# First attention: key stack in two fp32r products, reciprocals by way of DRAM, blank rows from the sync queue

## The chip, the cores and the metric

The kernel runs on one core of a Trainium2 chip. Its metric is the device time of one execution in microseconds (us), measured over several executions; the median of the three runs shown is 2788.42 us. The engines are TensorE (PE, with its weight loads apart as PEld), VectorE (DVE), ScalarE (ACT), GpSimd (POOL) and SyncE (SP, which here only issues transfers).

## What is computed

Four residual blocks follow one another: attention A with latent keys and values, a mixture of 32 experts, attention B, and the experts again. Only attention A is touched:

```python
c_q, c_kv = h @ W_DQ + b_DQ, h @ W_DKV + b_DKV        # 32 columns each
q = concat(c_q @ W_UQ + b_UQ, c_q @ W_QR + b_QR)      # 128 + 32 per head
k = concat(c_kv @ W_UK + b_UK, h @ W_KR + b_KR)       # 128 + 32 per head
attn = softmax(q @ k.T / sqrt(160))
o = (attn @ (c_kv @ W_UV + b_UV)) @ W_O + b_O
```

There are 8 batches of 512 tokens with 8 heads, so 64 items of one batch and head each, and everything is fp32.

## The kernel before

Three functions make attention A, each a block of its own that ends with a barrier of all engines.

`setup_a` loads the weights and folds them. For each head it makes `C.gt`, 65 rows by 128 columns, which takes the latent key (32 rows), the rotary key (32) and a row of ones (the bias) to the key stack of that head. PE starts when all loads have landed; after PE a few DVE copies end the block.

`prepare_a` goes through the 8 batches: norm, transposes, then the latents. ACT writes `kk` (65x512) out of PSUM with the bias, DVE copies it to `L.kk`, and DVE takes the batches in turn: in a slot it finishes one batch and norms the next but one.

`heads_a` runs the 64 items through a pipeline of slots. In slot u, PE makes the key stack of item u (`p_k`, one fp32 product), the scores of item u-1 in four tiles (`p_s`), and the row of negated maxima of item u-2 (`p_m`); the four heads of a group are also shifted and transposed (`p_t`), and weighted with the values (`p_o`) and with ones (`p_sum`, the sums of the softmax) a quarter per slot. Each engine has a fixed order in a slot, written out in its own `slot` function, and waits on semaphores. ACT splits the key stack (`khi`), DVE puts it together (`kst`). DVE takes the four maxima of an item, splits them in two parts (`maximum_parts`, L755 and L757), and only then can PE make `p_m` (L620). The scores tile t waits for the maximum of tile t-2.

For each group of four heads ACT copies `p_o` and `p_sum`; DVE then takes the reciprocals of all 128x512 sums, of which 32 partitions at a time hold the same numbers, in four parts of 128x128, one per slot (L734), and multiplies (L740). SP loads, per item, the 96 latent rows `cm` and, per batch, `kk`, `cmb` and `vt`. POOL fills a tile of blank rows and stores it 32 times to `expert_in` (one per two items, L558) and once to `token_rows` (L555), for the experts.

Of the kernel before, what the change touches and what calls it, by code (L numbers as in the profile page):

```python
# [22 lines left out]
ALU = mybir.AluOpType  # L23
# [12 lines left out]
KKW = DC + DR + 1  # L36
# [184 lines left out]
def setup_a(nc, keep, C, T):  # L221
# [5 lines left out]
    C.gt = keep.sb("gt", [KKW, HA, P])  # L227
# [3 lines left out]
    C.wkk = keep.sb("wkk", [P, DK, KKW])  # L231
    C.bias_c = keep.sb("bias_c", [P, 1])
    C.bias_kk = keep.sb("bias_kk", [KKW, 1])
    C.lo_c = keep.sb("lo_c", [P, 1])
    C.lo_k = keep.sb("lo_k", [P, 1])
    with ExitStack() as stack:
# [10 lines left out]
        sel = sp.sb("sel", [P, QT, KKW])  # L247
        puq, puk, puv = (sp.ps(x, [P, HA, DC + 1]) for x in ("puq", "puk", "puv"))
# [4 lines left out]
        loaded, turned, shaped, multiplied, one_row = (  # L253
            sp.sem(x) for x in ("loaded", "turned", "shaped", "multiplied", "one_row"))
# [5 lines left out]
        def _(eng):  # L260
# [27 lines left out]
        def _(eng):  # L288
# [9 lines left out]
            chain.did(eng.memset(C.wkk[:, :, DC + DR:KKW], 0.0))  # L298
            chain.did(eng.memset(C.bias_kk[DC + DR:KKW, :], 1.0))
# [25 lines left out]
            for i in range(2):  # L325
                eng.tensor_copy(C.gt[:, 4 * i:4 * i + 4, :], pgt[i][:]).then_inc(one_row, 1)
# [4 lines left out]
            eng.memset(C.gt[KKW - 1:KKW, :, ROW_M:ROW_M + 2], 1.0)  # L331

        @block.tensor
        def _(eng):
# [19 lines left out]
            ins.then_inc(multiplied, 1)  # L354

# [46 lines left out]
def prepare_a(nc, C, T, L):  # L402
# [3 lines left out]
    with ExitStack() as stack:  # L406
# [58 lines left out]
        def _(eng):  # L465
            with eng.Fori(0, B) as b:
# [48 lines left out]
def heads_a(nc, C, T, L):  # L515
# [4 lines left out]
    SHIFT, WEIGH, COPY, NORM = 5, 6, 6, 10  # L520
    with ExitStack() as stack:
        sp = Space(nc, stack, "ha")
        cmb = [sp.sb(f"cmb{i}", [KS, S], F32R) for i in range(2)]
        kk = [sp.sb(f"kk{i}", [KKW, S]) for i in range(2)]
        vt = [sp.sb(f"vt{i}", [P, QT, 2 * DC]) for i in range(2)]
        cm = [sp.sb(f"cm{i}", [KST, S], F32R) for i in range(RB)]
        kst = [sp.sb(f"kst{i}", [P, S], F32R) for i in range(RB)]
        khi = [sp.sb(f"khi{i}", [P, S], F32R) for i in range(2)]
# [3 lines left out]
        sums = [sp.sb(f"sums{i}", [P, S]) for i in range(2)]  # L532
# [18 lines left out]

        @block.gpsimd
        def _(eng):
            blank_rows(eng, blank, blank_ready)
            eng.dma_start(T["xs"][TOKENS:TOKENS + CAP, :].rearrange("(i p) d -> p i d", p=P), blank[:, :, 0:D]).then_inc(blank_stored, 16)  # L555
# [3 lines left out]
            eng.wait_ge(blank_stored, 16 * (E + 1))  # L559
# [9 lines left out]

        @block.sync  # L570
        def _(eng):
            def loads(turn):
                for p in range(R):
                    c, h = p // HA, p % HA
                    b = turn * 2 + c
                    if h == 0:
                        wait_apart(eng, C, k_psum, b * HA - HA)
                        eng.dma_start(kk[c][:], L.kk[:, b, :]).then_inc(kk_loaded[c], 16)
                        wait_apart(eng, C, s_psum, (b * HA - HA) * QT)
                        eng.dma_start(cmb[c][:].bitcast(F32), L.cm[:, b, :].bitcast(F32)).then_inc(cmb_loaded[c], 16)  # L580
                    if h == 2:
                        wait_apart(eng, C, ones_done, b * HA - HA)
                        eng.dma_start(vt[c][:], L.vt[:, b, :, :]).then_inc(vt_loaded[c], 16)
                    wait_apart(eng, C, t_psum, (turn * (R // FOUR) + p // FOUR) * 16 - 19 + h % FOUR)
                    eng.dma_start(cm[p % RB][0:ROW_KB, :].bitcast(F32), L.cm[0:ROW_KB, b, :].bitcast(F32)).then_inc(cm_loaded[p % RB], 16)
# [8 lines left out]
            for i in range(RB):  # L594
                eng.wait_ge(cm_loaded[i], NA // RB * 16)

        @block.tensor
        def _(eng):
            def key_stack(x):
# [4 lines left out]
                eng.matmul(p_k[:], C.gt[:, x.p % HA, :], kk[c][:], start=True, stop=True).then_inc(k_psum, 1)  # L604
# [26 lines left out]
            def weighted(x, t, out, columns, copied, done):  # L631
# [4 lines left out]
                for h in range(FOUR):  # L636
                    ins = eng.matmul(out[h * DC:(h + 1) * DC, :], vt[x.p // HA][:, t, columns], pt[t % 2][:, h, :],
# [3 lines left out]
            def slot(u, item):  # L641
# [14 lines left out]
                if to_weigh:  # L656
                    weighted(to_weigh, w, p_o, slice(0, DC), o_copied, values_done)
# [4 lines left out]
                if to_weigh:  # L662
                    weighted(to_weigh, w, p_sum, slice(DC, 2 * DC), sums_ready, ones_done)
# [5 lines left out]
            pipeline(eng, NA, R, NORM + FOUR - 1, slot)  # L669

        @block.scalar
        def _(eng):
            def key_high(x):
                eng.wait_ge(k_psum, x.n + 1)
                wait(eng, kst_ready, x.n - 1)
                eng.activation(khi[x.p % 2][:], p_k[:], ACT.Copy).then_inc(khi_ready, 1)
# [14 lines left out]
            def copied(x):  # L691
# [5 lines left out]
                eng.activation(sums[i][:], p_sum[:], ACT.Copy).then_inc(sums_ready, 1)  # L697

            def slot(u, item):
                to_shift, t = stepped(item, u, SHIFT)  # L700
                to_copy, w = stepped(item, u, COPY)
                if to_shift:
                    exponential(to_shift, t, 0)
                if x := item(0):
                    key_high(x)
# [5 lines left out]
                if to_copy and w == QT - 1:  # L711
                    copied(to_copy)
# [1126 lines left out]
```

## Time and profile before

| | |
|---|---|
| median of three runs | 2788.42 us (2786.96 to 2797.18) |
| the profiled execution | 2798.21 us, of which span 2796.6 us |
| PE busy | 2417.8 us, 86% of the span |
| DVE, ACT, POOL busy | 56%, 48%, 46% |
| mean granted clock of PE | 0.93 of full speed |
| the three functions in the span | 7.5 to 498.0 us |

A row of the timeline gives the start, the busy time, the engine, the line, the operation, its output and inputs with shapes, and in square brackets how long the engine sat idle before it and which work released it. Where several instructions stand in one row (x4), the time runs to the end of the last. Starts of matmuls are those of the records; their ends are modelled, since matmuls overlap.

### The profile page before, as it was taken

How to read it: one execution, taken by the hardware profiler on the slowest of the kernel's cores; microseconds unless marked ns; L12 is line 12 of the kernel's file. 1: busy time of each engine (PE TensorE's matmuls, PEld its weight loads, DVE VectorE, ACT ScalarE, POOL GpSimd, SP SyncE). 2: the span in 40 equal slices, each digit the busy share in tenths (PEclk: the TensorE clock that was granted, in tenths of full speed). 3: DMA queues.
4: the chain of work that ended last, by engine and by line, in shares of the span. 5: the costliest groups of instructions: out<-in, count | busy, mean ns of one | idle time of the engine just before them, and what ended most of it. 6: DMA issues, size and time to landing. Idle time of an engine off the chain costs nothing. (4 is left out here: it accounts for less than half of the span.)

```text
span 2796.6 us, 49157 instructions
## 1 busy us (share of the span) xinstructions
PE 2417.8 (86%) x15468; PEld 1784.4 (64%) x15468; DVE 1554.6 (56%) x3654; ACT 1338.6 (48%) x3213; POOL 1283.9 (46%) x1353
## 2 busy tenths in 40 slices
PE   4799999688499999389999999999888884999993
PEld 2343333455499999366666666666566654999993
DVE  3678887566255555256665665655534452555551
ACT  1367777122255555246655565656501112565551
POOL 0100000377378888523333333333314463878885
PEclk8789999888799999689999999999989987999996
DMA  3123332243478787521111111111134434787775
GB/s 91 61 83 118 122 109 99 84 147 123 149 167 181 163 180 170 97 72 52 56 49 45 56 52 46 52 55 53 62 138 143 143 108 146 165 182 161 175 168 101
DMA packets 214983, 309.34 MB, mean 111 GB/s; under 512 B 19646, under 2 KB 170130, under 8 KB 214680
## 3 DMA queue, kind: packets, MB, share of 16 engines
q1 hardware_dynamic: 144872, 177.44, 20.3%
q0 software_dynamic: 69808, 127.64, 20.2%
q10 hardware_dynamic: 128, 2.10, 0.2%
q8 instruction: 90, 1.47, 0.2%
q14 instruction: 85, 0.70, 0.1%
HBM read 133.84 MB, written 157.19 MB: 104 GB/s over the span
## 5 line engine op out<-in xcount | busy, mean ns | idle before, releaser
L1532 POOL TENSOR_SCALAR hb_pr<-hb_pr,hb_rec 128x128 f32<-128x128 f32 (+3 forms) x512 | 262.5, 529 | 429.0 <-DVE hb_rec L1724 428.9
L1675 ACT ACTIVATE hb_pr<-hb_p_s,hb_nmax 128x128 f32<-128x128 f32 (+3 forms) x512 | 265.0, 524 | 222.6 <-DVE hb_nmax L1720 222.6
L1380 POOL DMA_INDIRECT token_rows<-ea_y,ea_token x160 | 262.9, 1643 | 89.7 <-issue 49.8
L1380 POOL DMA_INDIRECT token_rows<-eb_y,eb_token x160 | 260.0, 1625 | 89.0 <-issue 49.7
L1720 DVE TENSOR_REDUCE hb_nmax<-hb_p_s 128x2 f32<-128x256 f32 (+3 forms) x256 | 204.5, 820 | 12.4 <-PE hb_p_s L1598 6.2
L1611 PE MATMUL hb_p_t<-k_ident,hb_pr 128*128 128x128 f32 x1280 | 178.1, 278 | 28.2 <-POOL hb_pr L1532 20.7
L751 DVE TENSOR_REDUCE ha_nmax<-ha_p_s 128x1 f32<-128x512 f32 x256 | 174.9, 690 | 47.2 <-PE ha_p_s L613 40.3
L689 ACT ACTIVATE ha_pt<-ha_p_t 128x512 f32<-128x512 f32 x256 | 146.5, 598 | 85.8 <-PE ha_p_t L629 83.8
L1611 PEld LDWEIGHTS hb_p_t<-k_ident,hb_pr 128*128 128x128 f32 x1280 | 140.4, 141 | 70.5 <-issue 31.4
L558 POOL DMA_DIRECT2D expert_in<-ha_blank x32 | 28.1, 877 | 332.8 <-ACT ha_pt L689 322.2
L941 POOL DMA_INDIRECT expert_in<-mb_h,mb_index x128 | 127.4, 995 | 55.5 <-issue 37.2
L1623 PE MATMUL hb_p_o<-hb_pt,hb_v 128*64 128x512 f32 (+3 forms) x1024 | 151.9, 439 | 0.8 <-ACT hb_pt L1693 0.8
L941 POOL DMA_INDIRECT expert_in<-ma_h,ma_index x128 | 126.3, 987 | 55.0 <-issue 37.5
L629 PE MATMUL ha_p_t<-ha_cm,ha_kst 100*128 100x512 f32 x256 | 143.8, 564 | 3.5 <-ACT ha_pt L689 3.5
L629 PEld LDWEIGHTS ha_p_t<-ha_cm,ha_kst 100*128 100x128 f32 x256 | 48.7, 191 | 127.5 <-issue 62.1
L1318 DVE TENSOR_TENSOR eb_hid<-eb_act,eb_p 128x320 f32<-128x320 f32 x128 | 62.1, 485 | 121.4 <-ACT eb_act L1255 121.3
L1318 DVE TENSOR_TENSOR ea_hid<-ea_act,ea_p 128x320 f32<-128x320 f32 x128 | 62.1, 485 | 120.4 <-ACT ea_act L1255 120.1
L1178 PE MATMUL ea_p<-ea_xt_hi,ea_w_hi 128*128 128x320 f32 x512 | 120.3, 316 | 4.9 <-DVE ea_w_lo L1334 4.9
L1178 PE MATMUL eb_p<-eb_xt_hi,eb_w_hi 128*128 128x320 f32 x512 | 120.3, 316 | 4.9 <-DVE eb_w_lo L1334 4.9
L1623 PEld LDWEIGHTS hb_p_o<-hb_pt,hb_v 128*64 128x64 f32 x1024 | 68.0, 136 | 80.2 <-issue 69.6
L1040 PE MATMUL mb_p_y<-mb_wo_t,mb_oT 128*128 128x256 f32 x512 | 114.7, 383 | 4.1 <-DVE mb_wo_t L967 2.7
L1178 PE MATMUL eb_p<-eb_xt_hi,eb_w_lo 128*128 128x320 f32 x512 | 117.2, 310 | 0.0
(387 smaller groups left out, 6582.3 us busy)
## 6 DMA issues: line engine op xcount, KB each, us to landing
ea_w<-in_L_ffn_w SPq DMA_DIRECT2D x96, 256.0 KB
eb_w<-in_L_ffn_w SPq DMA_DIRECT2D x96, 256.0 KB
expert_in<-ha_blank POOLq DMA_DIRECT2D x32, 722.5 KB, 4.7
ea_xin<-expert_in SPq DMA_DIRECT2D x32, 722.5 KB
expert_in<-hb_blank POOLq DMA_DIRECT2D x32, 722.5 KB, 4.8
eb_xin<-expert_in SPq DMA_DIRECT2D x32, 722.5 KB
heads_b_out<-hb_o SPq DMA_DIRECT2D x64, 256.0 KB, 2.0
mb_oT<-heads_b_out SPq DMA_DIRECT2D x8, 2048.0 KB, 12.9
```

The source lines that it names most:

```text
L629: eng.matmul(p_t[h % 2][:], kst[i][0:KST, t * P:(t + 1) * P], cm[i][:], start=True, stop=True).then_inc(t_psum, 1)
L689: eng.activation(pt[t % 2][:, h, :], p_t[h % 2][:], ACT.Exp, scale=SCALE_A).then_inc(exp_done, 1)
L751: eng.tensor_reduce(nmax[x.p % RK][:, t:t + 1], p_s[t % 2][:], AX, ALU.max, negate=True).then_inc(max_done, 1)
L941: eng.indirect_dma_start(T["xe"], bass.IndirectOffsetOnAxis(ap=M.index[x.p][:, t, k:k + 1], axis=0), h2[x.p][:, t, :], None, bounds_check= ...
L1178: ins = eng.matmul(out, left(a, k), right(b, k), start=(n == 0), stop=(n == len(steps) - 1))
L1318: eng.tensor_tensor(hid[:, m, c * CHUNK:(c + 1) * CHUNK], act[q % 2][:], p_3[q % 2][:, 0:CHUNK], ALU.mult).then_inc(hid_ready, 1)
L1380: eng.indirect_dma_start(T["xs"], bass.IndirectOffsetOnAxis(ap=token[x.p][:, i:i + 1], axis=0), y[x.p % 2][:, i, :], None, bounds_check=TO ...
L1532: ins = eng.tensor_scalar(pr[x.p % 2][:, h, part], pr[x.p % 2][:, h, part], rec[:, t, h:h + 1], 1.0, ALU.mult, ALU.mult)
L1611: ins = eng.transpose(p_t[:, h, at * P:(at + 1) * P], pr[x.p % 2][:, h, OFF[t] + s * P:OFF[t] + (s + 1) * P], C.ident[:])
L1623: ins = eng.matmul(p_o[h * DB:(h + 1) * DB, s * P:S], v[x.p // 4 % 2][:, s, at:at + DB], pt[x.p % 2][:, h, s, s * P:S], start=(s == 0), st ...
L1675: ins = eng.activation(pr[x.p % 2][:, h, part], p_s[t % 2][:, h, 0:(t + 1) * P], ACT.Exp, bias=nmax[:, t, h:h + 1], accum_out=sums[:, t, h ...
L1720: eng.tensor_reduce(nmax[:, t, :], p_s[t % 2][:, :, 0:(t + 1) * P], AX, ALU.max, negate=True).then_inc(max_done, 1)
```

## The change

The key stack becomes two fp32r products that add up in PSUM: `C.gt` is split in a high part and the rest, `kk` is held as 128 rows (the high part on 64, the rest on 64), and `gt_high` takes all 128 rows, `gt_low` the upper 64. The bias is no row of the product any more: `setup_a` works it out per head (`bias_k`), ACT adds it to the lower part and DVE to the sum. `setup_a` gets four loads more, and DVE the split after PE. In `prepare_a` ACT makes one pass more (`khi`), for which DVE waits, and DVE's copy becomes an operation with two inputs. The sums of a group go as 4x512 to DRAM, come back as 128x16, and after one short reciprocal go to DRAM and back spread over 128x512; SP issues the transfers and waits between them. The 33 blank stores move from POOL's queue to SP's, the one to `token_rows` ahead of the first `kk`.

```diff
-            load(C.wkk[:, :, 0:DC], T["W_DKV"].rearrange("(k p) n -> p k n", p=P))
-            load(C.wkk[:, :, DC:DC + DR], T["W_KR"].rearrange("(k p) n -> p k n", p=P))
-            load(C.bias_kk[0:DC, :], column("b_DKV"))
-            load(C.bias_kk[DC:DC + DR, :], column("b_KR"))
+            for a in (0, KD):
+                load(C.wkk[:, :, a:a + DC], T["W_DKV"].rearrange("(k p) n -> p k n", p=P))
+                load(C.wkk[:, :, a + DC:a + KD], T["W_KR"].rearrange("(k p) n -> p k n", p=P))
+                load(C.bias_kk[a:a + DC, :], column("b_DKV"))
+                load(C.bias_kk[a + DC:a + KD, :], column("b_KR"))
...
-            eng.memset(C.gt[KKW - 1:KKW, :, ROW_M:ROW_M + 2], 1.0)
+            eng.memset(gt[KD:KKW, :, ROW_M:ROW_M + 2], 1.0).then_inc(one_row, 1)
+            eng.tensor_copy(C.gt_high[0:KD, :, :], gt[0:KD, :, :]).then_inc(one_row, 1)
+            eng.wait_ge(one_row, 4)
+            eng.tensor_copy(C.gt_high[KD:P, :, :], C.gt_high[0:KD, :, :].bitcast(F32))
+            eng.tensor_tensor(C.gt_low[:], gt[0:KD, :, :], C.gt_high[0:KD, :, :].bitcast(F32), ALU.subtract)
+            eng.wait_ge(bias_psum, 1)
+            eng.tensor_copy(C.bias_k[:], pqr[:, 0, 0:HA]).then_inc(one_row, 1)
+            eng.wait_ge(one_row, 5)
+            eng.tensor_scalar(C.bias_k_lo[:], C.bias_k[:], C.lo_k[:, 0:1], None, ALU.mult)
...
-                    eng.wait_ge(kk_ready, x.n + 1)
-                    eng.tensor_scalar(L.kk[:, x.n, :], kk[:], 1.0, None, ALU.mult)
+                    eng.wait_ge(kk_high, x.n + 1)
+                    eng.scalar_tensor_tensor(L.kk[:, x.n, :], khi[:].bitcast(F32), C.lo_kk[:, 0:1], kk[:], ALU.mult, ALU.add)
...
+                eng.wait_ge(kk_ready, b + 1)
+                eng.activation(khi[:], kk[:], ACT.Copy).then_inc(kk_high, 1)
...
-    SHIFT, WEIGH, COPY, NORM = 5, 6, 6, 10
+    SHIFT, WEIGH = 5, 6
+    COPY, FETCH, INVERT, SPREAD, NORM = 9, 10, 11, 12, 14
...
-            with eng.Fori(0, E) as e:
-                wait_apart(eng, C, exp_done, e * (NA // E) * QT)
-                eng.dma_start(T["xe"].rearrange("(e i p) d -> e p i d", i=CT, p=P)[e], blank[:]).then_inc(blank_stored, 16)
...
+            eng.wait_ge(blank_ready, 2)
+            eng.dma_start(T["xs"][TOKENS:TOKENS + CAP, :].rearrange("(i p) d -> p i d", p=P), blank[:, :, 0:D]).then_inc(blank_stored, 16)
...
+            def fetched(x):
+                wait_apart(eng, C, sums_ready, four(x) + 1)
+                eng.dma_start(T["sums"][four(x)], sums[0:P:DC, :]).then_inc(sums_stored, 16)
+                wait_apart(eng, C, sums_stored, four(x) * 16 + 16)
+                wait_apart(eng, C, rec_done, four(x))
+                wait_apart(eng, C, recs_stored, four(x) * 16)
+                eng.dma_start(rec[:], T["sums"].rearrange("f h (r c) -> f (h r) c", r=DC)[four(x)]).then_inc(sums_fetched, 16)
+
+            def spread_over(x):
+                wait_apart(eng, C, rec_done, four(x) + 1)
+                eng.dma_start(T["recs"].rearrange("f h (r c) -> f (h r) c", r=DC)[four(x)], rec[:]).then_inc(recs_stored, 16)
+                wait_apart(eng, C, recs_stored, four(x) * 16 + 16)
+                wait_apart(eng, C, u_done, four(x))
+                for h in range(FOUR):
+                    eng.dma_start(spread[h * DC:(h + 1) * DC, :], T["recs"][four(x), h:h + 1, :].to_broadcast([DC, S])).then_inc(recs_spread, 16)
+
+            def slot(u, item):
+                if x := item(0):
+                    loads(x)
+                    if x.p % 2 == 0:
+                        eng.dma_start(T["xe"].rearrange("(e i p) d -> e p i d", i=CT, p=P)[x.turn * (R // 2) + x.p // 2], blank[:]).then_inc(blank_stored, 16)
+                if (x := item(FETCH)) and u % FOUR == FETCH % FOUR:
+                    fetched(x)
+                if (x := item(SPREAD)) and u % FOUR == SPREAD % FOUR:
+                    spread_over(x)
...
-                eng.matmul(p_k[:], C.gt[:, x.p % HA, :], kk[c][:], start=True, stop=True).then_inc(k_psum, 1)
+                eng.matmul(p_k[:], C.gt_high[:, x.p % HA, :], kk[c][:], start=True, stop=False)
+                eng.matmul(p_k[:], C.gt_low[:, x.p % HA, :], kk[c][0:KD, :], start=False, stop=True).then_inc(k_psum, 1)
...
-                eng.activation(khi[x.p % 2][:], p_k[:], ACT.Copy).then_inc(khi_ready, 1)
+                eng.activation(klo[:], p_k[:], ACT.Identity, scale=C.lo_k[:, 0:1], bias=C.bias_k_lo[:, x.p % HA:x.p % HA + 1]).then_inc(klo_ready, 1)
...
+                wait(eng, sums_stored, four(x) * 16)
+                eng.activation(sums[:], p_sum[:], ACT.Copy).then_inc(sums_ready, 1)
...
-                eng.reciprocal(part_sums, part_sums).then_inc(rec_done, 1)
+            def reciprocals(x):
+                wait_apart(eng, C, sums_fetched, four(x) * 16 + 16)
+                eng.reciprocal(rec[:], rec[:]).then_inc(rec_done, 1)
...
-                eng.wait_ge(rec_done, four(x) * QT + QT)
-                eng.tensor_tensor(L.ut[:, x.turn * 2 + x.p // HA, i, :], o[i][:], sums[i][:], ALU.mult).then_inc(u_done, 1)
+                wait_apart(eng, C, recs_spread, four(x) * 64 + 64)
+                eng.tensor_tensor(L.ut[:, x.turn * 2 + x.p // HA, i, :], o[i][:], spread[:], ALU.mult).then_inc(u_done, 1)
...
-                eng.scalar_tensor_tensor(kst[x.p % RB][:], khi[x.p % 2][:].bitcast(F32), C.lo_k[:, 0:1], p_k[:],
-                                         ALU.mult, ALU.add).then_inc(kst_ready, 1)
+                eng.scalar_tensor_tensor(kst[x.p % RB][:], p_k[:], C.bias_k[:, x.p % HA:x.p % HA + 1], klo[:].bitcast(F32),
+                                         ALU.add, ALU.add).then_inc(kst_ready, 1)
```

On PE a slot of `heads_a` begins with the key stack; this is the stretch from the last scores of an item to the maxima `p_m`, before:

```order
L613 MATMUL ha_p_s<-ha_kst,ha_cmb 128x512
L604 MATMUL ha_p_k<-ha_kk,a_gt 128x512
L629 MATMUL ha_p_t<-ha_cm,ha_kst 128x512
L613 MATMUL ha_p_s<-ha_kst,ha_cmb 128x512
L620 MATMUL ha_p_m<-k_identr,ha_mrow 128x128
```

and after:

```order
L651 MATMUL ha_p_k<-ha_kk,a_gt_high 128x512
L652 MATMUL ha_p_k<-ha_kk,a_gt_low 128x512
L677 MATMUL ha_p_t<-ha_cm,ha_kst 128x512
L661 MATMUL ha_p_s<-ha_kst,ha_cmb 128x512
L668 MATMUL ha_p_m<-k_identr,ha_mrow 128x128
L677 MATMUL ha_p_t<-ha_cm,ha_kst 128x512
```

One row became two, and `p_m` stands in the same place behind them. On SP the loads of the first 16 items stood alone; these are the first 8:

```order
L578 DMA ha_kk<-l_kk 65x512
L580 DMA ha_cmb<-l_cm 98x512
L585 DMA ha_cm<-l_cm 96x512 x2
L583 DMA ha_vt<-l_vt 128x256
L585 DMA ha_cm<-l_cm 96x512 x6
```

Now each group of four heads brings two blank stores, each with a store of the group's numbers behind it (items 10 to 14):

```order
L627 DMA expert_in<-ha_blank 128x5x289
L609 DMA head_sums<-ha_sums 4x512
L613 DMA ha_rec<-head_sums 128x16
L605 DMA ha_cm<-l_cm 96x512 x2
L627 DMA expert_in<-ha_blank 128x5x289
L617 DMA head_reciprocals<-ha_rec 128x16
L621 DMA ha_spread<-head_reciprocals 32x512 x4
L605 DMA ha_cm<-l_cm 96x512 x2
```

SP waits for `head_sums` and for `head_reciprocals` to land before it issues the next row.

## Rows read from the trace of the kernel before

**Rows 1.** A stretch: length, busy PE, PEld, DVE, ACT, POOL; clock, DMA, GB/s.

```profile
164.70:293.50 128.80, 128.80 (x650) 49.98 (x650) 111.59 (x195) 97.37 (x229) 10.49 (x12) 1.00 0.36 118
```

**Rows 2.** Waits from 170 to 290 us: who waits for whom, us, times, longest.

```profile
PEld ha_p_m L620 <- DVE ha_mrow L757: 6.6, 22, 0.3
```

**Rows 3.** Timeline of one slot of heads_a, PE and DVE.

```profile
304.80 0.40 PE L613 MATMUL ha_p_s<-ha_kst,ha_cmb 98*128 98x512 f32 x1
...
305.04 1.02 PE L604 MATMUL ha_p_k<-ha_kk,a_gt 65*128 65x512 f32 x2
...
305.24 0.69 DVE L751 TENSOR_REDUCE ha_nmax<-ha_p_s 128x1 f32<-128x512 f32 x1
...
306.13 0.40 PE L613 MATMUL ha_p_s<-ha_kst,ha_cmb 98*128 98x512 f32 x1
...
306.39 0.19 PEld L620 LDWEIGHTS ha_p_m<-k_identr,ha_mrow 128*128 128x128 f32 x1 [0.30 <-DVE ha_mrow L757]
...
310.18 0.39 PE L613 MATMUL ha_p_s<-ha_kst,ha_cmb 98*128 98x512 f32 x1
```

**Rows 4.** Timeline behind the last key stack, PE and DVE.

```profile
466.62 0.40 PE L613 MATMUL ha_p_s<-ha_kst,ha_cmb 98*128 98x512 f32 x1
...
466.86 0.40 PE L629 MATMUL ha_p_t<-ha_cm,ha_kst 100*128 100x512 f32 x1
...
467.06 0.69 DVE L751 TENSOR_REDUCE ha_nmax<-ha_p_s 128x1 f32<-128x512 f32 x1
...
468.21 0.33 PE L620 MATMUL ha_p_m<-k_identr,ha_mrow 128*128 128x128 f32 x1 [0.72 <-DVE ha_mrow L757]
```

**Rows 5.** The view of rows 1, instructions on p_k alone (no POOL column).

```profile
122.70:159.40 36.70, 14.40 (x15) 3.90 (x16) 5.18 (x7) 4.17 (x7) 0.52 0.31 97
```

**Rows 6.** Timeline of one of the first slots of heads_a.

```profile
130.81 2.08 PE L604 MATMUL ha_p_k<-ha_kk,a_gt 65*128 65x512 f32 x2
...
133.35 1.33 DVE L751 TENSOR_REDUCE ha_nmax<-ha_p_s 128x1 f32<-128x512 f32 x2 [0.99 <-PE ha_p_s L613]
...
135.39 2.08 PE L604 MATMUL ha_p_k<-ha_kk,a_gt 65*128 65x512 f32 x2
```

**Rows 7.** Timeline of setup_a.

```profile
15.86 0.42 SPq L264 DMA_DIRECT2D a_bias_kk<-in_L_attn_a_b_KR  x1
...
18.95 0.31 PE L339 MATMUL sa_puq<-k_ident,sa_uq 33*128 33x33 f32 x1 [12.38 <-DMA a_bias_kk<-in_L_attn_a_b_KR]
...
24.58 0.69 DVE L322 COPY sa_buv<-sa_uvt 128x1024 f32<-128x1024 f32 x1
```

**Rows 8.** Timeline of prepare_a, one batch.

```profile
74.51 0.67 ACT L475 ACTIVATE pa_kk<-pa_p_kk,a_bias_kk 65x512 f32<-65x512 f32 x1
74.76 0.75 DVE L443 SCALAR_TENSOR_TENSOR l_cm<-pa_chi,a_lo_c,pa_csum 98x512 f32 x1 [0.82 <-ACT pa_chi L472]
...
75.43 0.42 DVE L446 TENSOR_SCALAR l_kk<-pa_kk 65x512 f32 x1
```

**Rows 9.** Timeline of the start of heads_a.

```profile
119.62 1.03 SPq L578 DMA_DIRECT2D ha_kk<-l_kk  x1
...
121.47 1.12 POOL L555 DMA_DIRECT2D token_rows<-ha_blank  x1 [0.33 <-POOL ha_blank L511]
...
122.72 2.07 PE L604 MATMUL ha_p_k<-ha_kk,a_gt 65*128 65x512 f32 x2 [4.21 <-DMA ha_kk<-l_kk]
```

**Rows 10.** Timeline of the end of heads_a.

```profile
492.50 3.39 DVE L734 RECIPROCAL ha_sums<-ha_sums 128x128 f32<-128x128 f32 x4 [11.03 <-ACT ha_sums L697]
495.99 0.69 DVE L740 TENSOR_TENSOR a_ut<-ha_o,ha_sums 128x512 f32<-128x512 f32 x1
```

**Rows 11.** DMA issues (page): queue, count, KB each, median us to landing.

```profile
expert_in<-ha_blank POOLq DMA_DIRECT2D x32, 722.5 KB, 4.7
...
heads_b_out<-hb_o SPq DMA_DIRECT2D x64, 256.0 KB, 2.0
...
k_x<-token_rows SPq DMA_DIRECT2D x16, 256.0 KB, 2.8
```

More of the change, by code:

```diff
@@ L354, in _ @@
             ins.then_inc(multiplied, 1)
+            eng.wait_ge(one_row, 3)
+            for h in range(HA):
+                ins = eng.matmul(pqr[:, 0, h:h + 1], gt[:, h, :], C.ident[0:KKW, KD:KKW], start=True, stop=True)
+            ins.then_inc(bias_psum, 1)
 class Norm:
@@ L531, in heads_a @@
         pt = [sp.sb(f"pt{i}", [P, FOUR, S]) for i in range(2)]
-        sums = [sp.sb(f"sums{i}", [P, S]) for i in range(2)]
+        sums = sp.sb("sums", [P, S])
+        rec = sp.sb("rec", [P, FOUR * S // P])
+        spread = sp.sb("spread", [P, S])
+        ones = sp.sb("ones", [P, DC])
         o = [sp.sb(f"o{i}", [P, S]) for i in range(2)]
@@ L568, in stepped, with _ @@
             return item(first + step), step
+        @block.gpsimd
+        def _(eng):
+            blank_rows(eng, blank, blank_ready)
         @block.sync
         def _(eng):
[L572 to L585, printed above, removed]
@@ L590, in _ @@
+            pipeline(eng, NA, R, NORM, slot)
             for c in range(2):
@@ L629, in shifted, with weighted @@
                 eng.matmul(p_t[h % 2][:], kst[i][0:KST, t * P:(t + 1) * P], cm[i][:], start=True, stop=True).then_inc(t_psum, 1)
-            def weighted(x, t, out, columns, copied, done):
+            def weighted(x, t, out, left, copied, done):
                 if t == 0:
@@ L636, in weighted @@
                 for h in range(FOUR):
-                    ins = eng.matmul(out[h * DC:(h + 1) * DC, :], vt[x.p // HA][:, t, columns], pt[t % 2][:, h, :],
+                    ins = eng.matmul(out[h * DC:(h + 1) * DC, :], left, pt[t % 2][:, h, :],
                                      start=(t == 0), stop=(t == QT - 1), tile_position=(0, h * DC))
@@ L710, in slot @@
                     exponential(to_shift, t, 2)
-                if to_copy and w == QT - 1:
-                    copied(to_copy)
+                if (x := item(COPY)) and u % FOUR == COPY % FOUR:
+                    copied(x)
                 if to_shift:
                     exponential(to_shift, t, 3)
-            pipeline(eng, NA, R, NORM + FOUR - 1, slot)
+            pipeline(eng, NA, R, NORM, slot)
         @block.vector
         def _(eng):
+            eng.memset(ones[:], 1.0).then_inc(one_ready, 1)
             eng.memset(one[:], 1.0).then_inc(one_ready, 1)
-            eng.wait_ge(one_ready, 1)
+            eng.wait_ge(one_ready, 2)
             for i in range(RK):
                 eng.memset(mrow[i][:].bitcast(F32), 0.0).then_inc(one_ready, 1)
-            eng.wait_ge(one_ready, RK + 1)
+            eng.wait_ge(one_ready, RK + 2)
             for i in range(RK):
                 eng.tensor_copy(mrow[i][:, :, 0:2], one[:]).then_inc(one_ready, 1)
-            def reciprocals(x, part):
-                if part == 0:
-                    eng.wait_ge(sums_ready, four(x) + 1)
-                columns = slice(part * P, (part + 1) * P)
-                part_sums = sums[x.p // FOUR % 2][:, columns]
-                eng.reciprocal(part_sums, part_sums).then_inc(rec_done, 1)
+            def reciprocals(x):
+                wait_apart(eng, C, sums_fetched, four(x) * 16 + 16)
+                eng.reciprocal(rec[:], rec[:]).then_inc(rec_done, 1)
             def normalised(x):
@@ L760, in slot @@
             def slot(u, item):
-                to_norm, part = stepped(item, u, NORM)
                 if x := item(1):
@@ L768, in slot @@
                     maximum(x, 2)
-                if to_norm:
-                    reciprocals(to_norm, part)
+                if (x := item(INVERT)) and u % FOUR == INVERT % FOUR:
+                    reciprocals(x)
                 if x := item(1):
@@ L773, in slot @@
                     maximum_parts(x)
-                if to_norm and part == FOUR - 1:
-                    normalised(to_norm)
-            pipeline(eng, NA, R, NORM + FOUR - 1, slot)
+                if (x := item(NORM)) and u % FOUR == NORM % FOUR:
+                    normalised(x)
+            pipeline(eng, NA, R, NORM, slot)
 def probabilities(eng, C, M, b, chain):
```

92 lines of the change are left out of this document (52 added, 40 removed).

## The prediction

> **What bounds the kernel now.** The page's table of lines puts the three changed functions in the first 498 us of the span, so I read the stage, not the shares of the whole span: first busy time by stretch, then the waits of one stretch, then the timeline of single slots. The first view misleads. From 164.7 to 293.5 us, 24 slots of `heads_a`, PE is busy for 128.80 of 128.80 us at full clock, DVE for 111.6, ACT for 97.4 [rows 1]; by that PE sets the pace, and a slot of 128.80 / 24 = 5.37 us loses what is taken from PE. The waits say otherwise: in all of the 22 slots between 170 and 290 us the weight load of `p_m` waits for DVE's `mrow`, 0.30 us each time [rows 2]. Matmul ends are modelled, so this wait doesn't show as idle PE.
>
> The timeline shows the loop. The last scores of an item start at 304.80, DVE's maximum of them at 305.24 (0.44 later), and `p_m` can load at 306.39: 1.59 us from `p_s` to `p_m`. Then PE runs through two products of scores, three of `p_t`, `p_o` and `p_sum` to the next last scores at 310.18, 3.79 us [rows 3]. 1.59 + 3.79 = 5.38: the whole slot is this loop, and the key stack lies inside the 1.59, beside DVE's work. PE's own way through these 1.59 us is just as long: scores to key stack 0.24 (304.80 to 305.04), key stack and one `p_t` 1.09 (to 306.13), the next scores 0.24. So two ways end together, and the DVE one ends last.
>
> The trace shows what a shorter key stack does there. Behind item 63 the pipeline runs on without one: `p_t` follows the scores at once (466.62, 466.86). Still `p_m` starts at 468.21, again 1.59 us after the scores, and now PE is seen to wait for DVE, 0.72 us [rows 4]. DVE's maximum again starts 0.44 after the scores, which is the scores' own latency.
>
> **The change part by part.** *Key stack and reciprocals in the steady slots.* A fp32r product of 512 columns takes 0.24 us from start to start (304.80 to 305.04), the fp32 one 1.09 - 0.24 = 0.85 [rows 3]. Two for one save 0.85 - 0.48 = 0.37 us of PE in each of 64 slots, 24 us of work. In 57 steady slots none of it lies on the path: `p_m` waits 0.37 longer [rows 4]. DVE loses a reciprocal of 0.94 per slot (four in 3.39 at the end [rows 10]), but that lies between the maxima, and the last maximum waits for the scores in any case. ACT's and DVE's passes over `p_k` change their operands, not their shape, and end before the next slot needs them. The term is 0. Bounds: a gain of 57 x 0.37 = 21 us were the loop read wrongly, no loss, since no instruction is added to the loop.
>
> *The first slots.* Up to 159.4 us the granted clock is 0.52 of full speed, about the 1.2 GHz level, and seven key stacks fall in it (seven passes on DVE and on ACT) [rows 5]. There the loop is another: `p_k` at 130.81, first maximum at 133.35, next `p_k` at 135.39, 4.58 us, with DVE idle 0.99 for the scores that stand behind the key stack [rows 6]. A key stack at this clock takes 1.7, two fp32r products 0.96; 0.74 goes from each of seven slots, 5.2 us. A little comes back, as less of the stage is left to run at that clock: -5.0. Bounds: -5.9 (a half of 1.7 in each) and 0 (DVE's own passes fill the slot).
>
> *`setup_a`.* PE waits for the last load, issued at 15.86 and busy 0.42 on SP [rows 7]. Four more of the kind: +1.7. Behind PE, DVE makes two copies of 1024 columns (such a copy took 0.69 [rows 7]), a subtraction of 1024 with two inputs (0.75 per 512 in [rows 8], so 1.5) and two small operations with waits, some 0.2: +3.1 (2.3 if all go like the copy, 4.7 if all go like the other). The bias products on PE run beside the copies. Nothing covers this block, since it ends in a barrier.
>
> *`prepare_a`.* DVE takes `kk` as soon as it is free, at 75.43, a quarter of a us after ACT has it (74.51 + 0.67 = 75.18). Now ACT makes a second pass, some 0.67 like the first, so DVE starts at 75.92, half a us later, and its operation grows from 0.42 to 0.75 like the other one with two inputs [rows 8]. DVE goes straight on to the next norm, so it pays 0.49 + 0.33 = 0.82 in each of 8 batches: +6.6 (5.6 with a shorter pass, 7.2 with a wait of its own).
>
> *Start of `heads_a`.* SP issued `kk` at 119.62 and PE began at 122.72, 3.10 later. Now SP waits for the blank tile, ready shortly ahead of 121.47, and issues a store of 640 KB first, so `kk` goes out at about 121.7 [rows 9]: +2.1, and more where it queues behind those bytes. A store of 722.5 KB takes 4.7 to land and one of 256 KB 2.0 [rows 11], so 640 KB ahead cost up to 2.2; `kk` has twice the bytes too. I take +3.5 (2.1 to 4.8).
>
> *End of `heads_a`.* Behind the last copy of sums DVE took 3.39 + 0.69, from 492.50 to 496.68: 4.2 us [rows 10]. Now four hops by DRAM stand there: store 2.0, load 2.8 (a DRAM store and load of 256 KB [rows 11]), reciprocal 0.2, store 2.0, four issues of 0.42 with the last one's 2.8, multiplication 0.7, 0.2 of waits: 12.0, so +7.8. The Trainium skill says the same of such hops by size: "DMA: Bandwidth & Descriptors", section "Anatomy of one DMA", gives about 2.0 us fixed for each, whatever the bytes; by that figure the hops are 2.0 each, 10.4 in all, an estimate of +6.2 here, and the sum below would come to 2804.5. The store's row agrees with it, the load's is 0.8 above. Bounds from the rows alone: all hops like the store (+6.2), all like the load with half a us more each (+11).
>
> *POOL.* Its 33 stores leave no mark on the steady slots: the slot of [rows 3], with none, takes 5.38, and the 24 of [rows 1], with twelve, 5.37 each. Moving them gives 0 and loads SP (second rival).
>
> Sum: 1.7 + 3.1 + 6.6 + 3.5 - 5.0 + 0 + 7.8 = +17.7 us. The profiled execution took 2798.2 (span 2796.6), 0.35% above the median; all terms lie in 500 us that don't depend on that, so they go on the median: 2788.4 + 17.7 = **2806 us**. With all bounds it is +12 to +28 where the steady slots stay as they are.
>
> **The rivals.** *Not slower: the slot shortens after all.* If the last maximum starts 0.44 after the scores because DVE is still at the reciprocal, and not because of the scores, it starts sooner once the reciprocal is gone, and 0.37 per slot comes back: 17.7 - 21 = -3, 2785 us. For it: by DVE's order the reciprocal stands just ahead of that maximum. Against it: the distance is 0.44 in [rows 4] too, to the hundredth, which a queue wouldn't give. It decides where the loop shortens by over 0.31 us.
>
> *Slower still: SP comes too late.* The sums of a group are copied on ACT near the end of a slot, and DVE needs them back two slots on, some 10 us later. In between SP issues a blank store, then the sums, waits, and loads: 2.7 (4.7 less 2.0 [rows 11]) for bytes ahead, 2.0, 2.8, and three issues of 0.4 to 0.9 make about 9. Before, these bytes went by POOL's queue beside SP's. The Trainium skill ("DMA: Bandwidth & Descriptors", "Queues, rings and completion order") says that each queue row has rings of its own, consumed in order, and that an engine takes turns between rows: by that small stores now stand behind the blank bytes, where they would have been interleaved. No row here shows a small store behind a blank one. If the load is 1.5 us late, DVE stands in front of the last maximum, and the loop pays in each of some 14 groups: 21 more, 2827 us. The same holds of `kk` for a new batch, issued behind that wait. It decides from where those 9 us become 10.
>
> *It doesn't do what it says.* Were ACT's new Identity in another table set than Exp, 64 slots would load tables; the order of instructions shows none in `heads_a`, so no chance is set aside.
>
> **How the numbers follow.** The forecast has 0.62, SP too late 0.18, the shorter slot 0.20 (of it 0.07 with more than the 0.37, since DVE's relief is larger). The range leaves out half of each rival: 2784 to 2826, with the forecast's own +12 to +28 as 2800 to 2816. About 0.5%, 14 us, is what a measurement can tell from no change: over 2802.4 lie nearly all of the late SP and 0.50 of the forecast, 0.68; under 2774.5 the 0.07; within, 0.25.
>
> **What would show it.** Right: steady slots still 5.37 us, 1.59 from the last scores to `p_m`, with the wait for `mrow` at about 0.67 instead of 0.30; batches of `prepare_a` 0.8 longer; PE's first key stack some 15 us later in the span than 122.72; 12 us from the last sums to the last product. Wrong: steady slots near 5.0; or a wait of DVE for `ha_rec` or of PE for `ha_kk` in every fourth or eighth slot; or a clock that stays at its lower level for other slots than the first seven.

## The result, and the profile after

The changed kernel takes 2811.24 us (median of 5 runs; the kernel before, beside it, 2789.0): a ratio of 1.0073, 95% interval 1.0055 to 1.0090, which is +20 us (the two medians lie 22 apart). A later comparison of the same two gave 1.0056 (1.0043 to 1.0069), +16 us. The change is slower by about the forecast 0.6%; the forecast of +17.7 lies between the two ratios, and 2811 is 5 us above the forecast time. The traces of the first pair give +17.0 up to the first product behind attention A (500.94 to 517.92), those of the second pair +18.1. Term by term less of it was foreseen:

| term, us | forecast | trace | second pair |
|---|---|---|---|
| `setup_a`, four more loads | +1.7 | +0.6 | +0.5 |
| `setup_a`, the rest | +3.1 | +2.6 | +3.7 |
| `prepare_a` | +6.6 | +9.0 | +8.2 |
| start of `heads_a` to the first key stack | +3.5 | +2.6 | +2.6 |
| slots 0 to 7 | -5.0 | -1.5 | -0.7 |
| slots 8 to 62 | 0 | -1.8 | -1.7 |
| last key stack to the first product of the next stage | +7.8 | +5.5 | +5.6 |
| sum | +17.7 | +17.0 | +18.1 |

The view of [rows 1] for 24 slots after, by stretches:

```profile
178.02:306.68 128.66, 128.66 (x649) 47.80 (x648) 93.52 (x179) 101.63 (x229) 0.00 (x0) 1.00 0.42 130
```

128.66 / 24 = 5.36 us per slot, against 5.37. DVE lost 18 us of work in this stretch, and nothing came of it. The waits from 183 to 303 us, as [rows 2]:

```profile
DVE ha_nmax L795 <- PE ha_p_s L661: 30.8, 59, 1.0
...
PEld ha_p_k L652 <- issue: 8.5, 23, 0.4
...
PEld ha_p_m L668 <- DVE ha_mrow L801: 6.6, 22, 0.3
```

`p_m` still waits 0.30 us, not 0.67, and a new wait stands above it: the weights of the second product, 0.37 each time, for nothing the profile names. One slot of the timeline, as [rows 3]:

```profile
290.39 0.39 PE L661 MATMUL ha_p_s<-ha_kst,ha_cmb 98*128 98x512 f32 x1
...
290.62 0.40 PE L651 MATMUL ha_p_k<-ha_kk,a_gt_high 128*128 128x512 f32 x1
290.82 0.69 DVE L795 TENSOR_REDUCE ha_nmax<-ha_p_s 128x1 f32<-128x512 f32 x1 [0.96 <-PE ha_p_s L661]
290.95 0.18 PEld L652 LDWEIGHTS ha_p_k<-ha_kk,a_gt_low 64*128 64x128 f32 x1 [0.37 <-issue]
290.95 0.49 PE L652 MATMUL ha_p_k<-ha_kk,a_gt_low 64*128 64x512 f32 x1
...
291.38 0.50 PE L677 MATMUL ha_p_t<-ha_cm,ha_kst 100*128 100x512 f32 x1
...
291.71 0.40 PE L661 MATMUL ha_p_s<-ha_kst,ha_cmb 98*128 98x512 f32 x1
...
291.98 0.19 PEld L668 LDWEIGHTS ha_p_m<-k_identr,ha_mrow 128*128 128x128 f32 x1 [0.30 <-DVE ha_mrow L801]
...
295.75 0.40 PE L661 MATMUL ha_p_s<-ha_kst,ha_cmb 98*128 98x512 f32 x1
```

DVE's way is the old one: 0.43 to the maximum, 1.59 to `p_m`. With the reciprocal gone DVE now idles 0.96 ahead of that maximum, and the maximum starts no sooner. The slot of [rows 3] shows how little room there was before:

```profile
304.18 0.94 DVE L734 RECIPROCAL ha_sums<-ha_sums 128x128 f32<-128x128 f32 x1
```

It ended at 305.12, 0.12 ahead of the maximum at 305.24, so it did not hold it up. But PE's way didn't get shorter. From key stack to scores it takes 1.09, as before: 0.33 to the second product, 0.43 to `p_t`, 0.33 to the scores, where I had counted 0.24 for each step.

The start of the stage, as [rows 9]; SP waits for the blank tile:

```profile
131.84 1.30 POOL L529 MEMSET ha_blank<- 128x1445 f32 x1 [16.45 <-POOLq L153]
...
133.38 0.39 SPq L592 DMA_DIRECT2D token_rows<-ha_blank  x1
133.83 0.62 SPq L598 DMA_DIRECT2D ha_kk<-l_kk  x1
...
137.51 0.80 PE L651 MATMUL ha_p_k<-ha_kk,a_gt_high 128*128 128x512 f32 x1 [7.60 <-DMA ha_kk<-l_kk]
```

5.67 us from the blank tile to the key stack, 3.10 before. The end, as [rows 10]:

```profile
503.45 0.60 ACT L745 ACTIVATE ha_sums<-ha_p_sum 128x512 f32<-128x512 f32 x1 [0.26 <-PE ha_p_sum L685]
504.14 0.60 SPq L609 DMA_DIRECT2D head_sums<-ha_sums  x1
506.11 0.35 SPq L613 DMA_DIRECT2D ha_rec<-head_sums  x1
507.97 0.25 DVE L778 RECIPROCAL ha_rec<-ha_rec 128x16 f32<-128x16 f32 x1 [8.14 <-DMA ha_rec<-head_sums]
508.31 0.36 SPq L617 DMA_DIRECT2D head_reciprocals<-ha_rec  x1
509.90 1.73 SPq L621 DMA_DIRECT2D ha_spread<-head_reciprocals  x4
513.31 0.69 DVE L784 TENSOR_TENSOR a_ut<-ha_o,ha_spread 128x512 f32<-128x512 f32 x1 [5.09 <-DMA ha_spread<-head_reciprocals]
```

From the end of the sums (504.05) to the end of the multiplication (514.00) it is 9.95 us where 12.0 were forecast. The hops are 1.97, 1.86, 1.59 and, with four issues, 3.41.

Setup and one batch of `prepare_a`, as [rows 7, 8] (the first two rows are the last load's issue and PE's start):

```profile
17.90 0.42 SPq L270 DMA_DIRECT2D a_bias_kk<-in_L_attn_a_b_KR  x1
19.55 0.31 PE L354 MATMUL sa_puq<-k_ident,sa_uq 33*128 33x33 f32 x1 [12.83 <-DMA a_bias_kk<-in_L_attn_a_b_KR]
...
119.48 0.67 ACT L493 ACTIVATE pa_kk<-pa_p_kk,a_bias_kk 128x512 f32<-128x512 f32 x1
...
120.18 0.63 ACT L495 ACTIVATE pa_khi<-pa_kk 128x512 fp32r<-128x512 f32 x1
...
120.85 0.75 DVE L464 SCALAR_TENSOR_TENSOR l_kk<-pa_khi,a_lo_kk,pa_kk 128x512 fp32r<-128x512 f32 x1 [0.49 <-ACT pa_khi L495]
```

The last load is issued 2.04 us later than before, but PE starts only 0.60 later: from that issue to PE's start it was 3.09 us, and is 1.65 now. DVE waits 0.49 for ACT and works 0.75 instead of 0.42: to the hundredth what was forecast, and the batches are 9.44 us apart instead of 8.56.

### The profile page after: what moved, and what is told of

Same layout as the page of the kernel before. It is cut to its first block and busy times, and to the rows that moved or that the text cites. A ratio compares the mean times of both kernels' runs of the same rounds, so it can differ in the third digit from the quotient of the medians.

```text
span 2810.4 us, 49390 instructions
## 1 busy us (share of the span) xinstructions
PE 2415.8 (86%) x15484; PEld 1778.6 (63%) x15484; DVE 1506.5 (54%) x3611; ACT 1354.8 (48%) x3221; POOL 1263.8 (45%) x1320
## 5 line engine op out<-in xcount | busy, mean ns | idle before, releaser
L415 POOL TENSOR_TENSOR ma_ln_rstd<-ma_ln_var,k_mhalf 128x4 f32<-128x4 f32 x8 | 8.3, 1035 | 410.8 <-DVE ma_ln_var L399 410.8
L677 PE MATMUL ha_p_t<-ha_cm,ha_kst 100*128 100x512 f32 x256 | 125.7, 493 | 2.3 <-ACT ha_pt L736 2.3
L1221 PE MATMUL ea_p<-ea_xt_hi,ea_w_lo 128*128 128x320 f32 x512 | 117.2, 310 | 0.0
```

Of the source, the lines that this page charges most:

```text
L677: eng.matmul(p_t[h % 2][:], kst[i][0:KST, t * P:(t + 1) * P], cm[i][:], start=True, stop=True).then_inc(t_psum, 1)
L1221: ins = eng.matmul(out, left(a, k), right(b, k), start=(n == 0), stop=(n == len(steps) - 1))
```

## The experiments

Each ratio is against the kernel before, run beside it; the changed kernel stands at 1.0073 and 1.0056. "Slots" are the mean distance of the key stacks 8 to 63, counted from 0: 5.40 us in the kernel before (5.36 without two long slots, at the turns of its loop), 5.36 in the changed one.

**The 64-row product.** In the changed kernel `gt_low` gets 64 rows of zeros below, and the second product takes all 128 rows of `kk`:

```diff
-                eng.matmul(p_k[:], C.gt_low[:, x.p % HA, :], kk[c][0:KD, :], start=False, stop=True)
+                eng.matmul(p_k[:], C.gt_low[:, x.p % HA, :], kk[c][:], start=False, stop=True)
```

> The changed kernel, with the second key-stack product on 128 rows (the lower 64 of its weights are zeros) instead of 64. Theory A: the stall around the 64-row product is what kept PE's way at 1.09 us from the key stack to the next scores, and DVE's way of 1.59 us from the last scores to p_m ends at the same time. Then the way from key stack to scores falls to about 0.72, the wait of p_m for mrow grows from 0.30 to about 0.67, and steady slots stay at 5.37 us. The seven slots at half clock lose about 0.4 us each, so about 2808 us. Rival B: PE alone sets the pace: steady slots 5.0 us, about 2788 us. Rival C: the row count is not the cause: still 1.09 us and 0.30 us, 2811 us.

Measured: 2800.78 us, 1.0037 (1.0022 to 1.0051), slots 5.36. The timeline of one slot:

```profile
284.94 0.39 PE L662 MATMUL ha_p_s<-ha_kst,ha_cmb 98*128 98x512 f32 x1
...
285.17 0.40 PE L652 MATMUL ha_p_k<-ha_kk,a_gt_high 128*128 128x512 f32 x1
285.17 0.19 PEld L653 LDWEIGHTS ha_p_k<-ha_kk,a_gt_low 128*128 128x128 f32 x1
...
285.40 0.40 PE L653 MATMUL ha_p_k<-ha_kk,a_gt_low 128*128 128x512 f32 x1
...
285.64 0.40 PE L678 MATMUL ha_p_t<-ha_cm,ha_kst 100*128 100x512 f32 x1
...
285.88 0.40 PE L662 MATMUL ha_p_s<-ha_kst,ha_cmb 98*128 98x512 f32 x1
...
286.52 0.19 PEld L669 LDWEIGHTS ha_p_m<-k_identr,ha_mrow 128*128 128x128 f32 x1 [0.68 <-DVE ha_mrow L802]
```

Twice the rows, and the way is 0.38 shorter: 0.23 for each step, 0.71 in all. The wait of `p_m` is now the 0.68 that was forecast for the change, and the slot keeps its length, as [rows 4] had said it would. In slots 0 to 7 the gain is there: 36.3 us, against 40.5 after and 42.0 before, so -5.7, next to the forecast's -5.0. Theory A holds, B and C fall. The time is 7 us under A's 2808: slots 0 to 7 lose 4.2 against the changed kernel instead of 2.8, and by the traces most of the rest lies in `prepare_a` and in the later stages, which this edit leaves alone.

**`p_m` later.** On top of that, `p_m` moves behind the second `p_t` and the second scores:

```diff
-                if x := item(2):
-                    maximum_rows(x)
                 if to_shift:
                     shifted(to_shift, t, 1)
                 if x := item(1):
                     scores(x, 1)
+                if x := item(2):
+                    maximum_rows(x)
```

> As the run with 128 rows, and p_m stands two places later on PE, behind the second p_t and the second scores of the slot. Theory A: with both ways shortened the steady slots fall to about 5.05 us, so 57 x 0.32 = 18 us below the run with 128 rows: about 2790 us. Rival B: p_m was never waited for, so nothing comes on top of the run with 128 rows. Rival C: 5.37 us slots, 2811 us.

Measured: 2773.47 us, 0.9935 (0.9912 to 0.9958), slots 4.95, 22 us off the 55 slots. The loop by DVE was what held the shorter key stack back: behind the scores `p_m` started after 0.64 (285.88 to 286.52), and in its new place it starts after 0.24 (mean of 22 slots). The gain is even larger than with A's 5.05. Part of it is the place of `p_m` alone, as the same move in the kernel before shows:

> The kernel before, with p_m two places later on PE and nothing else. Theory A: with the fp32 key stack PE's own way is as long as the one by DVE, so p_m loses its wait and the slot keeps its 5.34 to 5.37 us: 2788 us, within 2. Rival: the loop by DVE alone sets the slot, and each of 57 slots loses the wait of 0.30: about 2772 us.

Measured: 2782.31 us, 0.9968 (0.9950 to 0.9985), slots 5.21: neither of the two. The timeline of PE in the kernel before, from the first scores of a slot to `p_o`:

```profile
289.18 0.39 PE L613 MATMUL ha_p_s<-ha_kst,ha_cmb 98*128 98x512 f32 x1
...
289.44 0.33 PE L620 MATMUL ha_p_m<-k_identr,ha_mrow 128*128 128x128 f32 x1
...
289.89 0.40 PE L613 MATMUL ha_p_s<-ha_kst,ha_cmb 98*128 98x512 f32 x1
290.22 1.07 PE L637 MATMUL ha_p_o<-ha_pt,ha_vt 128*32 128x512 f32 x8
```

and with `p_m` later:

```profile
287.76 0.40 PE L613 MATMUL ha_p_s<-ha_kst,ha_cmb 98*128 98x512 f32 x1
...
288.47 0.23 PE L620 MATMUL ha_p_m<-k_identr,ha_mrow 128*128 128x128 f32 x1
288.63 1.07 PE L637 MATMUL ha_p_o<-ha_pt,ha_vt 128*32 128x512 f32 x8
```

The same four products ahead of `p_o` take 1.04 and 0.87. The wait for `mrow` itself was worth about 0.03 (scores to `p_m` 0.26, where other steps take 0.23), as A says of two ways that end together. The other 0.14 is in the steps between PE's products: to the first of the 32-column products it is 0.33 from the scores (289.89 to 290.22), and 0.16 from the narrow `p_m` (288.47 to 288.63). The same move in the changed kernel, with its second product on 64 rows:

> The changed kernel with p_m two places later on PE, its second product still on 64 rows. Theory A (two ways that end together, PE's and DVE's): with p_m out of the way only PE's way is left, and the stall around the 64-row product (0.37 us) stands in it: slots of 4.85 + 0.37 = about 5.2 us, so 9 us below the changed kernel, 2802. Rival: the 64-row stall hides in other waits of PE, and slots fall to 4.95 as on 128 rows: about 2788.

Measured: 2798.19 us, 1.0021 (1.0011 to 1.0032), slots 5.20. The slot is theory A's, but its terms were not: it is 4.95 + 0.25, where A had 4.85 + 0.37. With the loop out of the way the 64 rows cost 5.20 - 4.95 = 0.25 us per slot, less than the 0.38 of their own stretch, because with 128 rows the steps from the first scores to `p_o` take 0.12 longer (1.00 against 0.88, mean of 22 slots); what holds PE there isn't shown. The slots of the six:

| slots, us | `p_m` in its place | `p_m` later |
|---|---|---|
| fp32 key stack | 5.40 | 5.21 |
| two fp32r products, the second on 64 rows | 5.36 | 5.20 |
| two fp32r products on 128 rows | 5.36 | 4.95 |

In the old place of `p_m` the shorter key stack buys nothing, in the new one 0.25; with 64 rows it isn't shorter, and buys nothing in either.

**The reciprocals.** The changed kernel with DVE's four parts of 128x128 and no way by DRAM:

```diff
-                eng.reciprocal(rec[:], rec[:]).then_inc(rec_done, 1)
+                eng.reciprocal(part_sums, part_sums).then_inc(rec_done, 1)
...
-                eng.tensor_tensor(..., o[i][:], spread[:], ALU.mult).then_inc(u_done, 1)
+                eng.tensor_tensor(..., o[i][:], sums[i][:], ALU.mult).then_inc(u_done, 1)
```

> The changed kernel with the reciprocals of before (four parts of 128x128 on DVE, nothing by DRAM). Theory A: DVE's relief buys nothing in the steady slots (5.37 us) and the end of the stage is 5.5 us shorter: about 2806 us. Rival D: the key stack with its ACT and DVE passes needs DVE's relief: slots grow by 0.1 us or more, and the time is 2811 us or above.

Measured: 2802.37 us, 1.0047 (1.0033 to 1.0061), slots 5.37; from the last key stack to the next stage 40.35 us instead of 44.90. Theory A. DVE's 0.94 us per slot was free. It is even free at the faster pace, as the version with `p_m` later shows, with the old reciprocals and with those by DRAM (blank rows on POOL in both):

> The faster version (128 rows, p_m later) with the blank stores on POOL and the reciprocals of before on DVE. Theory A: DVE's 0.94 us reciprocal still fits between two maxima of a slot of 4.95 us, so the slots stay, the end of the stage is 4.5 us shorter and its start 2 us: about 2767 us. Rival D: at this pace DVE is short: slots of 5.1 us or more, 8 us back, 2775 us or more; then the way by DRAM pays for itself.

> The faster version (128 rows, p_m later, reciprocals by DRAM) with the blank stores on POOL: about 2 us from the start of the stage, 2771 us; by rival D this is the fastest of all, by theory A it is 4 us slower than the one with the old reciprocals.

Measured: 2771.66 and 2771.11 us, both 0.9923 (0.9910 to 0.9937 and 0.9909 to 0.9936). By the traces slots are 4.94 and 4.95, and the end takes 39.2 and 44.4 us: rival D falls. Yet the times are equal, where A had 4 us between them, since the later stages, which are the same code, took 2292.9 and 2282.8 us in the two profiles; 5 us can't be told apart here.

**The blank rows.** The 33 stores back on POOL's queue, as in the kernel before:

```diff
         @block.gpsimd
         def _(eng):
             blank_rows(eng, blank, blank_ready)
+            eng.dma_start(T["xs"][TOKENS:TOKENS + CAP, :]...)
+            with eng.Fori(0, E) as e:
...
         @block.sync
         def _(eng):
-            eng.wait_ge(blank_ready, 2)
-            eng.dma_start(T["xs"][TOKENS:TOKENS + CAP, :]...)
```

> The changed kernel with the blank stores on POOL's queue, as before. Theory A: what moving them cost is the start of the stage, 5.7 us from the blank tile to the first key stack instead of 3.1; of that about 2 us comes back (kk keeps its double bytes), steady slots stay at 5.36: 2 us below the changed kernel's 2811, about 0.6 to 0.7% above before. Rival: the blank bytes on SP's queue also delay the small transfers behind them, and with them the slots: 10 us or more come back.

Measured: 2805.60 us, 1.0046 (1.0033 to 1.0060), slots 5.37. From the blank tile's start to the first key stack it is 2.94 us, so all 2.7 come back and not the 2 of theory A: the double bytes of `kk` cost nothing. The small transfers behind the blank bytes had no price in the slots.

**Everything but the key stack.** The changed kernel with the fp32 key stack of before and what belongs to it (`setup_a`, `prepare_a`, the passes on ACT and DVE):

```diff
-                eng.matmul(p_k[:], C.gt_high[:, x.p % HA, :], kk[c][:], start=True, stop=False)
-                eng.matmul(p_k[:], C.gt_low[:, x.p % HA, :], kk[c][0:KD, :], start=False, stop=True)
+                eng.matmul(p_k[:], C.gt[:, x.p % HA, :], kk[c][:], start=True, stop=True)
```

> The changed kernel with the fp32 key stack of before (its setup, its batches of prepare_a, its passes on ACT and DVE), so reciprocals by DRAM and blank rows by SP alone. Theory A: the parts add up: +2.7 at the start, +5.5 at the end, -1.8 at two turns of the loop, slots of 5.37: about +6 us against before. Rival: DVE's relief shortens the slots when the key stack's own passes are not in the way: 5.2 us or less, 4 us or more below before.

Measured: 2801.99 us, 1.0042 (1.0027 to 1.0058), slots 5.39. The start adds 2.6, the end 5.7, so the parts add up to +8.3 by the trace, not to A's +6 (by the times it is +12, with an interval from +8 to +16). The other 8.7 of the +17.0 are the key stack's: 12.3 more in `setup_a` and `prepare_a`, 3.4 less in the slots. The two turns of the loop stay long here (6.44 and 6.19 us), so the gain of 1.8 there, which A put here, belongs to the key stack. And DVE's relief alone shortens no slot. At the turns it is ACT that starts sooner: the first `pt` of a turn, before,

```profile
293.92 0.80 PE L629 MATMUL ha_p_t<-ha_cm,ha_kst 100*128 100x512 f32 x1
...
296.18 0.60 ACT L689 ACTIVATE ha_pt<-ha_p_t 128x512 f32<-128x512 f32 x1 [2.16 <-PE ha_p_t L629]
```

and after:

```profile
307.44 0.50 PE L677 MATMUL ha_p_t<-ha_cm,ha_kst 100*128 100x512 f32 x1
...
308.11 0.60 ACT L736 ACTIVATE ha_pt<-ha_p_t 128x512 f32<-128x512 f32 x1 [0.87 <-PE ha_p_t L677]
```

Before, ACT starts 2.26 us behind `p_t`, where 0.96 is usual in that kernel; after, it keeps the usual 0.67 of the changed one. All four profiles with the old pass on ACT have this, all ten with the new one don't. What delays ACT there is not shown; the fetch of its instructions is one candidate. The Trainium skill ("Runtime: NRT & Kernel Launch", section "Instruction fetch mechanics") says that a taken branch can break the sequential prefetch and cost a fetch, which would fit a delay at the turns alone.

**The rest of the program.** Both kernels unchanged:

> The changed kernel unchanged, beside the kernel before on the same chip. The first 518 us of the trace account for +17.0 us. Theory A: the rest of the measured +20 comes from stages that the change doesn't touch, whose time goes up and down by some 4 us from profile to profile: here +15 to +22. Rival: the change costs 3 us or more in later stages, and their sum (2292.5 us in the first profile) is again 3 us above that of before, run beside it.

> The kernel before unchanged, for a second profile: by theory A its later stages take 2286 to 2296 us like those of every other kernel; by the rival they lie below all of the changed ones'. No difference in time.

Measured: 2806.73 us, 1.0056 (1.0043 to 1.0069), and 2792.92 us, 1.0005 (0.9996 to 1.0015). The first product behind attention A comes at 517.76 and 499.64 us, +18.1; what follows takes 2287.4 and 2285.0, in the first pair 2292.5 and 2295.7, and in the other kernels' profiles 2282.8 to 2294.8. Theory A: the change costs nothing there.

**A faster version.** The one with the old reciprocals, and POOL instead of DVE makes `L.kk` in `prepare_a`; ACT's pass `khi` covers the lower 64 rows alone, and ACT waits for POOL ahead of the next batch:

```diff
-                    eng.scalar_tensor_tensor(L.kk[:, x.n, :], khi[:].bitcast(F32), C.lo_kk[:, 0:1], kk[:], ALU.mult, ALU.add)
...
+                    eng.tensor_tensor(L.kk[:, x.n, :], kk[:], khi[:].bitcast(F32), ALU.subtract).then_inc(kk_kept, 1)
```

> The faster version with the old reciprocals and blank rows on POOL, and in prepare_a POOL instead of DVE makes the 128 rows of kk. Theory A: a batch is paid on DVE (0.75 of work and 0.49 of waiting for ACT), so 8.3 to 8.6 us per batch instead of 9.44, 6 to 9 us in all: 2763 to 2766 us. Rival: the longer chain by ACT and PE sets the batch, which stays at 9.4 us: 2771 us.

Measured: 2763.49 us, 0.9904 (0.9889 to 0.9919), the fastest here. That lies in A's range by luck: DVE's norms come 9.05 us apart where A had 8.3 to 8.6, and `prepare_a` is only 2.8 us shorter than with DVE. By the ratios the kernel is 5 us faster than with DVE; the traces show 4.3 of that ahead of the next stage. The timeline of a batch, first with DVE's pass:

```profile
75.61 1.38 DVE L407 TENSOR_SCALAR pa_hn<-k_x,pa_ln_mv,pa_ln_rstd 128x256 f32 x4 [1.24 <-POOL pa_ln_rstd L416]
```

then with POOL's:

```profile
81.84 1.27 POOL L461 TENSOR_TENSOR l_kk<-pa_kk,pa_khi 128x512 f32 x1
82.02 2.20 DVE L407 TENSOR_SCALAR pa_hn<-k_x,pa_ln_mv,pa_ln_rstd 128x256 f32 x4 [1.24 <-POOL pa_ln_rstd L416]
```

DVE saves 0.75 + 0.49 and loses 0.82 again, as its four passes beside POOL's take 2.20 instead of 1.38: the first of them 1.23 instead of 0.41, from 82.02 to 83.25, while POOL's runs until 83.11. The Trainium skill ("SBUF — State Buffer", section "SBUF: two separate sides") says that POOL and DVE, in some of DVE's operations, share a pair of ports that one of them holds for a whole instruction while the other stands still. The rows agree, though no run here shows that this pass is such an operation.

## Why the prediction was right, and where it wasn't

- *What bounds the slot*: right. The changed kernel alone doesn't show it: its slots stayed at 5.36, but PE's way was no shorter either. The run with 128 rows does, where PE's way is 0.38 shorter and the slot keeps its length, and the one with `p_m` later, where the slots fall. "The slot shortens after all" would have needed the reciprocal in the way of the last maximum; it ended 0.12 ahead, and without it the maximum still starts 0.43 behind the scores.
- *"Two for one save 0.85 - 0.48 = 0.37 us of PE"*: wrong. I took 0.24 from products on 98 rows and put it on one of 64. The stretch took 1.09 us as before, so the forecast 0.67 of waiting was 0.30. The steady slots didn't feel it, because the saving wasn't on the path.
- *The first slots*: mis-sized by the same mistake, -1.5 for -5.0; there the saving is on the path, and with 128 rows it came, -5.7. Of that, slots 0 to 5 give 3.8, where the forecast's 0.74 a slot makes 4.4; the other 1.9 is in slot 6, at a mean granted clock of 0.73 instead of 0.60.
- *`prepare_a`*: +9.0 for +6.6, outside its own bounds. The batches grew by 0.88, near the 0.82 (whose 0.49 holds 0.07 between the passes that the text doesn't name; the trace has it); the surplus is in the first batch, 2.1 longer. Its last products ran at half clock (the stretch view's clock column):

```profile
59.50:61.50 2.00, 2.00 (x4) 0.86 (x3) 0.82 (x2) 0.63 (x1) 0.00 (x0) 0.50 0.15 37
```

Before, they ran at full clock (1.00 from 55.5 to 57.5). In the second pair the first batch was shorter after than before, and `prepare_a` as a whole 8.2 longer: the first batch's part is chance.
- *The end*: +5.5 for +7.8. The step that failed is "load 2.8": I took it from a load with 256 KB, and the load of 8 KB took 1.86, the last of the four behind it 2.1; the four hops lie between 1.6 and 2.1 when the 1.3 of the three issues ahead is taken off the last. So +5.5 lies below the lower bound, which had every hop at the store's 2.0. The fixed part of about 2.0 us that the Trainium skill gives for a DMA ("DMA: Bandwidth & Descriptors", section "Anatomy of one DMA", there for transfers that GpSimd issues) was the better guide, with its estimate of +6.2.
- *`setup_a` and the start*: +3.2 for +4.8 and +2.6 for +3.5, each inside its bounds but for the loads, of which two thirds were hidden; `kk`'s bytes weighed nothing.
- *Slots 8 to 62*: "no instruction is added to the loop" was right, but that ACT's start also sets the two turns was not seen: -1.8.
- *SP too late*: no wait of DVE for `ha_rec` in any slot with a key stack, not even at 4.95 us.
- *The range*: the upper bounds as written add up to +29, not +28; nothing hangs on it.

That the sum is right to 1 us is luck: errors of +3.5 and +2.4 on one side meet -1.1, -0.5, -0.9, -1.8 and -2.3 on the other. The sign and the size class were earned by the first point and by the blocks ahead of and behind the loop, which nothing covers.

## What to carry to other kernels

Before an engine's work is cut, find the loop that closes the slot: here scores, maximum, split, `p_m`, scores. As long as it closes there, a cheaper key stack and a freed DVE buy nothing in the steady slots, and what they cost ahead of and behind the loop is the result; one move in PE's order took off 27 us behind the shorter key stack (2800.8 to 2773.5), and 8.5 in the kernel before. And a product's price is that of its place: neighbours and shape count, so take it from a row of the same shape.

## What was not expected of the hardware

A product with 64 rows of weights among products of 98 to 128 costs more than one with 128 rows, half of them zeros: 1.09 us against 0.71 for the same stretch. The Trainium skill ("TensorE: Matmul & The Clock Gate", section "Step-by-step: what each phase is for") says of loading weights that the row count doesn't matter to its time; the loads themselves agree (0.18 and 0.19 us), but with 64 rows they start later, after 0.37 us without work, and the products with them. And the first mixture stage, whose code is the same in all kernels, takes 225 to 231 us from its first product to the next stage's: 225 to 227 in the eight profiles with 74.8 us at the lower clock in its first 225 us, 227 to 231 in the six with 78.2 or 81.6. That is a spread as large as many effects that one would like to measure.
